# Neighbour counts of a graph: 131 ranges that follow the edges in place of 50 fixed ranges of nodes

## The chip, the cores and the metric

The kernel runs on one core of a Trainium2 chip, as one program. The metric is the device time of one launch in microseconds (us). The engines are TensorE (PE), VectorE (DVE), ScalarE (ACT), GpSimd (POOL) and SyncE (SP); SP, ACT and POOL issue the transfers.

## The reference

Four blocks run one after the other on 3,125 nodes of 256 features, with 50,000 edges sorted by destination: a two-layer graph attention, a mixture of eight experts, a graph convolution over five hops, and a slice attention. The change bears on the hops, whose matrix is made from the number of edges between each pair of nodes, with one loop per node:

```python
row = jnp.concatenate([edge_index[0], loop])
col = jnp.concatenate([edge_index[1], loop])
...
for _ in range(K):
    h = jax.ops.segment_sum(norm[:, None] * h[col], row, num_segments=n)
```

The inputs are drawn with a fixed seed. In them the sorted destinations run from 0 to 3,124, about 16 edges to a node.

## The kernel before

Nodes are padded to `NP` = 3,200 (25 blocks of 128) and edges to `EP` = 50,176, which is `ET` = 392 tiles of 128 edges. The padding edges all point from and to node 3,199. The program is a row of stages with a barrier between them: `graph_tables`, `counts`, `project_nodes`, then for each of two layers `lookup`, `edge_weights`, `aggregate`, and then `route`, `experts`, `combine_start`, `hops` and the slice stages.

`Counter` makes the 3,200 x 3,200 matrix of counts and stores it as `count_rows` in DRAM. It goes through 50 windows of 64 destination nodes; a window visits the pairs of edge tiles in which its nodes lie, 245 visits in all. For each tile a visit makes two one-hot matrices: `oh_src`, 128 edges x 1,600 (half of the sources), and `oh_dst`, 128 edges x 128 (64 destinations, twice, for the two halves). TensorE multiplies them in four pieces of 400 columns and adds into four PSUM banks; ScalarE copies the window out as 16-bit numbers (L885), and a transfer of 400 KB stores it (L913). VectorE makes both `oh_src` (L855) and one `oh_dst` (L853), ScalarE the other `oh_dst` (L874, L878). Which pairs a window visits is read from the table `window_pairs` into registers, so the visits are run-time loops (`Fori`) under run-time branches (`If`).

The first 34 windows are counted in the stage `counts`, where nothing else runs. The other 16 are counted inside `edge_weights`, four before and four after the node step in each layer; there 25 indirect gathers of POOL (L1066), and later 25 indirect scatters (L1073), lie beside them. In `experts` each expert's weights are loaded, its 512 rows multiplied twice and its result stored by POOL (L1766), which then lets VectorE write the next result. `hops` reads `count_rows` in order, 1,600 KB at a time.

Two idioms of waits matter. `Linked` makes a VectorE instruction signal a semaphore and then waits for that signal. In a written-out program the awaited value is a constant; inside a `Fori` it is worked out from the loop's register.

Of the kernel before, what the change touches and what calls it, by code (L numbers as in the profile page):

```python
# [23 lines left out]
WIN = 64  # L24
NW = NP // WIN
HALF = NP // 2
# [109 lines left out]
def graph_tables(nc, g, io):  # L136

    with ExitStack() as ctx:
# [10 lines left out]
        first_half, window_upto = s.sb("first_half", [P, P]), s.sb("window_upto", [P, NB, 2])  # L149
# [22 lines left out]
        with s.block() as block:  # L172
# [23 lines left out]
            def _(dve):  # L196
# [3 lines left out]
                link(nc.vector.tensor_copy(first_half[:, :], g.tri_upto[:, WIN - 1:WIN].to_broadcast([P, P])))  # L200
# [27 lines left out]
                with dve.Fori(0, ET // GRP // 2) as m:  # L228
# [26 lines left out]
                link(nc.vector.tensor_copy(window_upto[:, :, 1], upto[:, :]))  # L255
                link(nc.vector.tensor_tensor(t0[:, :], upto[:, :], total[:, :], ALU.subtract))
                link(nc.vector.tensor_tensor(window_upto[:, :, 0], t0[:, :], prefix[:, 128:128 + NB], ALU.add))
                link(nc.vector.tensor_copy(g.window_tiles[:, 1:NW + 1], window_upto[:, :, :].rearrange("p b k -> p (b k)")))
                link(nc.vector.tensor_scalar(g.window_tiles[:, 1:NW + 1], g.window_tiles[:, 1:NW + 1], 7, None,
                                             ALU.logical_shift_right))  # L260
                link(nc.vector.tensor_scalar(g.window_tiles[:, 1:NW + 1], g.window_tiles[:, 1:NW + 1], float(ET - 1), None,
                                             ALU.min))
                link(nc.vector.memset(g.window_tiles[:, 0:1], 0))
                link(nc.vector.tensor_scalar(g.window_pairs[:, :], g.window_tiles[:, :], 1, None, ALU.logical_shift_right))
# [16 lines left out]
            def _(pe):  # L281
# [22 lines left out]
                nc.tensor.matmul(prefix[:, 128:128 + NB], first_half[:, :], g.indeg[:, :], start=True, stop=True)  # L304
# [485 lines left out]
class Counter:  # L790
# [4 lines left out]
    BANKS = 4  # L795
    COLS = HALF // BANKS
    MAIN, EACH = 34, 4

    def __init__(self, nc, ctx, g):
        s = Space(nc, ctx, "cnt")  # L800
        self.g = g
        self.key, self.column = s.sb("key", [P, ET + 2]), s.sb("column", [P, ET])
        self.minus_first, self.minus_half = s.sb("minus_first", [P, NW]), s.sb("minus_half", [P, P])
        self.number, self.half16 = s.sb("number", [P, HALF], F16), s.sb("half16", [P, P], F16)
        self.oh = s.sb("oh", [P, 2, 2 * (HALF + P)], F16)
        self.zero16 = s.sb("zero16", [P, P], F16)
        self.lane, self.own_dst, self.own_src = s.sb("lane", [P, 1]), s.sb("own_dst", [P, 2, P], F16), s.sb("own_src", [P, WIN], F16)
        self.nodes, self.apart = s.sb("nodes", [P, 2, P]), s.sb("apart", [P, 2, P])
        self.out = [s.sb(f"out{i}", [P, HALF], F16) for i in range(2)]
        self.hot_a, self.numbered_a, self.far = s.sem("hot_a"), s.sem("numbered_a"), s.sem("far")  # L810
        self.hot, self.used, self.summed, self.read, self.stored = (
            [s.sem(f"{n}{i}") for i in range(2)] for n in ("hot", "used", "summed", "read", "stored"))
        s.arm()
        self.bank_set = [w % 2 if w < self.MAIN else 0 for w in range(NW)]
        self.turn = [self.bank_set[:w].count(self.bank_set[w]) for w in range(NW)]

    def oh_src(self, k, slot):
        return at(self.oh, slot)[:, k * HALF:(k + 1) * HALF]

    def oh_dst(self, k, slot):  # L820
        return at(self.oh, slot)[:, 2 * HALF + k * P:2 * HALF + (k + 1) * P]

    def bound(self, eng, w):

        return eng.value_load(self.g.window_pairs[0:1, w:w + 1], min_val=0, max_val=ET // 2 - 1)

    def tables_on_vector(self, dve, link, upper):
        g, column = self.g, self.column[:, :]
        link(dve.memset(self.zero16[:, :], 0.0))
        link(dve.tensor_scalar(self.half16[:, :], g.count[:, :], 0.5, None, ALU.mult))  # L830
        link(dve.tensor_scalar(self.minus_half[:, :], g.count[:, :], -0.5, None, ALU.mult))
        link(dve.tensor_scalar(self.minus_first[:, :], g.count[:, 0:NW], float(-WIN), None, ALU.mult))
        link(dve.tensor_copy(column, g.src_i[:, :]))
        link(dve.tensor_scalar(upper, column, float(HALF), None, ALU.is_ge))
        link(dve.scalar_tensor_tensor(column, upper, float(-HALF), column, ALU.mult, ALU.add))
        link(dve.tensor_scalar(column, column, float(-HALF // 2), None, ALU.add))
        link(dve.memset(self.key[:, ET:], 0.0))
        link(dve.tensor_copy(self.own_src[:, :], g.ident[:, 0:WIN]))
        for half in range(2):
            link(dve.tensor_scalar(self.own_dst[:, half, :], self.half16[:, :], self.lane[:, 0:1], 0.5 * half, ALU.subtract,  # L840
                                   ALU.is_equal))
        link(dve.scalar_tensor_tensor(self.key[:, 0:ET], upper, 0.5, g.dst_f[:, :], ALU.mult, ALU.add))

    def on_vector(self, dve, windows):

        def visit(p, w, then=None):

            found = None
            slot = (p + w) % 2
            for k in (1, 0):  # L850
                dve.wait_ge(self.used[k], after(p + w))
                if k:
                    dve.tensor_scalar(self.oh_dst(k, slot), self.half16[:, :], at(self.key, 2 * p + k),  # L853
                                      self.minus_first[:, w:w + 1], ALU.subtract, ALU.is_equal)
                dve.tensor_scalar(self.oh_src(k, slot), self.number[:, :], at(self.column, 2 * p + k), None,  # L855
                                  ALU.is_equal).then_inc(self.hot[k], 1)
                if then and k:
                    found = then()
            return found

        first = self.bound(dve, windows[0])
        for w in windows:
            last = visit(first, w, lambda: self.bound(dve, w + 1))
            with dve.If(last > first):
                with dve.Fori(first + 1, last + 1) as p:
                    visit(p, w)
            first = last

    def on_scalar(self, act, windows, whole, stores):

        def visit(p, w):
            slot = (p + w) % 2
            act.wait_ge(self.hot_a, after(p + w))
            act.activation(at(self.apart, slot), self.nodes[:, w % 2, :], ACT.Abs, bias=at(self.key, 2 * p)  # L874
# [6 lines left out]
        def evict(w):  # L881
# [5 lines left out]
            if stores:  # L887
                self.store(act, w)

        first = self.bound(act, windows[0])  # L890
        for w in windows:
# [6 lines left out]
            if two_sets:  # L898
                with act.If(last > first):
                    visit(first + 1, w)  # L900
# [1570 lines left out]
```

## Time and profile before

| | |
|---|---|
| median of three runs | 4073.5 us (4070.65 to 4082.29) |
| profiled execution, own time | 4062.7 us |
| its span | 4060.9 us, 50,571 instructions |
| busy: PE, DVE, ACT, POOL | 2569.5, 1898.1, 1058.4, 952.7 us |
| moved by DMA | 373.24 MB, mean 92 GB/s |

The span is the time from the profile's first instruction to its last. Busy times are sums over stages with different limits, so they don't say what bounds any one stage.

### The profile page before, as it was taken

What the parts mean: (1) busy time and instruction counts of PE and PEld (TensorE: products, weight loads), DVE (VectorE), ACT (ScalarE), POOL (GpSimd) and SP (SyncE); (2) the same over time, 40 slices, a digit from 0 to 9 for tenths busy, and PEclk for the clock granted to TensorE, in tenths of its full rate; (3) what the DMA queues carried; (4) which work ended last, traced back from release to release, by engine and by line L of the source; (5) the groups of instructions that cost most, each with busy time, mean ns of one, the idle gap of its engine ahead of it and who ended that gap; (6) DMA issues with size and microseconds to landing.
All of it is one profiled execution on the core that took longest, in us unless ns stands there. A gap on an engine that the chain in (4) does not pass through costs nothing. (4 is left out here: it accounts for less than half of the span.)

```text
span 4060.9 us, 50571 instructions
## 1 busy us (share of the span) xinstructions
PE 2569.5 (63%) x13057; PEld 1825.3 (45%) x13057; DVE 1898.1 (47%) x4287; ACT 1058.4 (26%) x2072; POOL 952.7 (23%) x963
## 2 busy tenths in 40 slices
PE   5488650535457716443355657669609999999677
PEld 2244330422235514331133445557508888888345
DVE  6577650783645616363333334500184444443553
ACT  6355410002201101001200000012136666665221
POOL 0000037004167760514445553110110000000000
PEclk9799975767778958656667777789859999999897
DMA  3111143211133431432133443223316555554001
GB/s 134 27 41 45 69 151 106 71 46 33 53 108 107 116 94 61 142 109 67 64 101 109 115 115 91 94 103 116 101 45 167 141 148 137 153 144 99 8 4 40
DMA packets 346125, 373.24 MB, mean 92 GB/s; under 512 B 46015, under 2 KB 302752, under 8 KB 342742
## 3 DMA queue, kind: packets, MB, share of 16 engines
q1 hardware_dynamic: 262698, 216.84, 18.1%
q0 software_dynamic: 44384, 114.75, 10.2%
q10 hardware_dynamic: 38880, 39.72, 3.0%
q8 instruction: 73, 1.20, 0.1%
q14 instruction: 90, 0.74, 0.1%
HBM read 308.84 MB, written 63.20 MB: 92 GB/s over the span
## 5 line engine op out<-in xcount | busy, mean ns | idle before, releaser
L659 POOL DMA_INDIRECT gat_ring<-hx_rows,src_i x784 | 783.4, 999 | 586.1 <-issue 229.4
L2041 PE MATMUL hop_sums<-pieces,hop_weights 128*128 128x512 f32 x3125 | 710.0, 390 | 131.4 <-ACT hop_weights L2010 131.4
L2041 PEld LDWEIGHTS hop_sums<-pieces,hop_weights 128*128 128x128 f32 x3125 | 587.4, 188 | 253.9 <-ACT hop_weights L2010 131.8
L1524 PE MATMUL agg_acc<-gat_ring,agg_oh 128*128 x976 | 309.7, 468 | 197.1 <-DVE agg_oh L1433 139.3
L2010 ACT ACTIVATE hop_weights<-hop_columns 128x640 fp32r<-128x640 f16 x625 | 404.0, 723 | 11.3 <-DMA hop_bias<-in_L_gnn_lin_b 11.3
L1524 PE MATMUL agg_acc<-agg_msg,agg_oh 128*128 x976 | 278.6, 437 | 198.4 <-issue 139.3
L784 PE MATMUL look_bank<-look_pieces,look_part 128*128 128x125 bf16 (+1 forms) x2352 | 171.7, 234 | 290.2 <-issue 203.7
L1524 PEld LDWEIGHTS agg_acc<-gat_ring,agg_oh 128*128 128x128 f32 x976 | 207.1, 229 | 294.9 <-issue 264.9
L855 DVE TENSOR_SCALAR cnt_oh<-cnt_number,cnt_column 128x1600 f16 x490 | 295.7, 633 | 67.7 <-DMA grf_edge<-in_edge_attr 44.3
L1524 PEld LDWEIGHTS agg_acc<-agg_msg,agg_oh 128*128 128x128 f32 x976 | 194.0, 212 | 280.1 <-issue 248.4
L1433 DVE TENSOR_SCALAR agg_oh<-agg_nodes,dst_f,w_cols 128x128 f32<-128x128 f32 x488 | 176.5, 406 | 302.0 <-remote 169.1
L949 PE MATMUL cnt_acc<-cnt_oh 128*128 x1352 | 259.4, 336 | 61.8 <-issue 36.2
L784 PEld LDWEIGHTS look_bank<-look_pieces,look_part 128*128 128x128 f16 x2352 | 139.4, 115 | 322.9 <-issue 249.7
L2054 DVE TENSOR_SCALAR hop_h<-hop_sums,all_dis 128x256 f32<-128x256 f32 x125 | 60.5, 484 | 343.3 <-PE hop_sums L2041 343.3
L949 PE MATMUL wts_acc<-cnt_oh 128*128 x608 | 150.6, 395 | 98.6 <-issue 86.2
L949 PEld LDWEIGHTS cnt_acc<-cnt_oh 128*128 x1352 | 130.3, 96 | 181.2 <-issue 145.4
L763 DVE TENSOR_TENSOR look_part<-look_bank,look_part 128x500 f32<-128x500 f32 (+1 forms) x154 | 95.4, 621 | 228.8 <-remote 121.1
L1436 DVE TENSOR_TENSOR agg_oh<-agg_nodes,dst_f 128x256 f32<-128x256 f32 x244 | 99.5, 421 | 214.9 <-DMA edge_w<-wts_v 89.6
L2103 POOL IOTA slc_valid<- 128x25 f32 x1 | 0.2, 163 | 781.7 <-POOLq L77 781.7
L853 DVE TENSOR_SCALAR cnt_oh<-cnt_half,cnt_key,cnt_minus_first 128x128 f16 x245 | 77.6, 317 | 214.1 <-PE cnt_acc L949 74.3
L878 ACT ACTIVATE cnt_oh<-cnt_apart,all_ones x245 | 98.4, 402 | 290.7 <-PE cnt_acc L949 114.1
L892 ACT ACTIVATE cnt_nodes<-cnt_minus_half,cnt_minus_first 128x128 f32<-128x128 f32 x50 | 19.4, 388 | 513.5 <-PEq L77 478.6
(409 smaller groups left out, 3285.0 us busy)
## 6 DMA issues: line engine op xcount, KB each, us to landing
hop_columns<-count_rows SPq DMA_DIRECT2D x60, 1600.0 KB, 7.8
look_part<-src_low SPq DMA_DIRECT2D x28, 896.0 KB
exp_w<-in_L_ffn_w SPq DMA_DIRECT2D x16, 1024.0 KB, 5.3
count_rows<-cnt_out SPq DMA_DIRECT2D x34, 400.0 KB
gat_ring<-hx_rows,src_i POOLq DMA_INDIRECT x784
hx_rows<-prj_row SPq DMA_DIRECT2D x50, 130.0 KB
agg_own<-hx_rows ACTq DMA_DIRECT2D x50, 130.0 KB
count_rows<-cnt_out ACTq DMA_DIRECT2D x16, 400.0 KB
```

Of the source, the lines that this page charges most:

```text
L659: pool.indirect_dma_start(out=self.ring[:, t % RING, :], out_offset=None, in_=self.g.hx_rows, in_offset=bass.IndirectOffsetOnAxis(ap=self. ...
L763: dve.tensor_tensor(prod[n % 2].rearrange("p (j v b) -> p j v b", j=GRP, v=V), bank[n % BANKS][:, 0:GRP * WIDE].rearrange("p (j v b) -> p ...
L784: mm = pe.matmul(bank[n % BANKS][:, k * WIDE:(k + 1) * WIDE], hot[c % 2][:, j * P:(j + 1) * P], pieces[:, piece, :], start=(piece == 0), s ...
L853: dve.tensor_scalar(self.oh_dst(k, slot), self.half16[:, :], at(self.key, 2 * p + k), self.minus_first[:, w:w + 1], ALU.subtract, ALU.is_e ...
L855: dve.tensor_scalar(self.oh_src(k, slot), self.number[:, :], at(self.column, 2 * p + k), None, ALU.is_equal).then_inc(self.hot[k], 1)
L878: act.activation(self.oh_dst(0, slot), at(self.apart, slot), ACT.Relu, scale=-2.0, bias=self.g.ones[:, 0:1]).then_inc(self.hot_a, 1)
L949: mm = pe.matmul(whole[i][:, n, 0:self.COLS], self.oh_dst(k, slot), self.oh_src(k, slot)[:, n * self.COLS:(n + 1) * self.COLS], start=Fals ...
L1433: hot = dve.tensor_scalar(oh[k][:, n, :], nodes[b % 2], at(g.dst_f, tile), at(g.w_cols, tile)[:, 0:1], ALU.is_equal, ALU.mult)
L1436: hot = dve.tensor_tensor(oh[k][:, :, :], nodes[b % 2].unsqueeze(1).to_broadcast([P, 2, P]), g.dst_f[:, bass.ds(4 * q + 2 * k, 2)].unsquee ...
L1524: mm = pe.matmul(sums, oh[k][:, n, :], moving[:, t:t + R], start=False, stop=False, skip_group_check=True)
L2010: act.activation(weights[:, q % SLOTS_W, :, :], columns[n % STAGES][:, c * GROUP:(c + 1) * GROUP, b % 2 * P:(b % 2 + 1) * P], ACT.Copy).th ...
L2041: mm = pe.matmul(sums[m % BANKS][:, :], weights[:, q % SLOTS_W, i, :], g.pieces[k % 2][:, t, :], start=(t == 0), stop=(t == NB - 1))
```

## The change

The destinations of the windows are no longer fixed. Window j covers edge tiles 3j to 3j+3 and the nodes that begin in its first three tiles; there are 131 windows, and what each does is known when the program is written. It makes up to four `dst_hot` of 128 rows (32 nodes x 4 quarters of the sources) in one VectorE instruction, three new `src_hot` of 800 columns, and two matmuls of 400 columns per tile. 67 windows are counted in `counts`, 64 in `edge_weights` (16 at each of the four places). They are stored, 200 KB each, in a new array `count_windows`.

A window has room for 32 nodes. VectorE finds on the chip whether one covers more, and if so sets `g.odd` to 1. The number of turns of a general loop, `AnyOrder`, is 1 + `g.odd` x (`ITEMS` - 1); it counts tile by tile and node range by node range, 32 nodes to a range, and scatters its sums into a part of `count_windows` of its own. `RowsInOrder`, in the stage `experts`, gathers the rows of `count_windows` in 25 blocks, from the one part or the other by `g.odd`, adds the loops of the nodes on POOL and writes `count_rows`. The padding edges are now spread over the 75 padding nodes 3,125 to 3,199. A transfer reads the last destination of every tile, from a new input `tile_last`.

```diff
-WIN = 64
-NW = NP // WIN
-HALF = NP // 2
+TRIPLE, SPAN, QUARTER = 3, 32, NP // 4
+WINDOWS = -(-ET // TRIPLE)
...
-    BANKS = 4
-    COLS = HALF // BANKS
-    MAIN, EACH = 34, 4
+    SRC, HOT, OUT = 9, 3, 3
+    BANKS = 2
+    COLS = QUARTER // BANKS
+    MAIN, EACH = 67, 16
...
+    @staticmethod
+    def tiles(j):
+
+        return range(TRIPLE * j, min(TRIPLE * j + TRIPLE + 1, ET))
...
     def on_vector(self, dve, windows):
+        for j in windows:
+            n = len(self.tiles(j))
+            if j >= self.HOT:
+                dve.wait_ge(self.summed, after(j - self.HOT + 1))
+            dve.tensor_tensor(self.dst_hot[:, j % self.HOT, 0:n, :], self.count16[:, :].unsqueeze(1).to_broadcast([P, n, P]),
+                              self.key[:, j, 0:n].unsqueeze(2).to_broadcast([P, n, P]), ALU.is_equal)
+            for t in self.tiles(j)[1 if j else 0:]:
+                if t >= self.SRC:
+                    dve.wait_ge(self.summed, after((t - self.SRC) // TRIPLE + 1))
+                made = dve.tensor_scalar(self.src_hot[:, t % self.SRC, :], self.number[:, :], self.column[:, t:t + 1], None,
+                                         ALU.is_equal)
+            made.then_inc(self.hot, 1)
...
+    def on_scalar(self, act, windows, whole, stores=True):
+        sets = len(whole)
+        for j in windows:
+            act.wait_ge(self.summed, after(j + 1))
+            if j >= self.OUT:
+                act.wait_ge(self.stored[j % self.OUT], after(16 * (j // self.OUT)))
+            act.activation(self.out[:, j % self.OUT, :].rearrange("p (n c) -> p n c", n=self.BANKS),
+                           whole[j % sets][:, :, 0:self.COLS], ACT.Copy).then_inc(self.read, 1)
             if stores:
+                self.store(act, j)
...
+            for i, t in enumerate(tiles):
+                for n in range(self.BANKS):
+                    mm = pe.matmul(whole[j % sets][:, n, 0:self.COLS], self.dst_hot[:, j % self.HOT, i, :],
+                                   self.src_hot[:, t % self.SRC, n * self.COLS:(n + 1) * self.COLS],
+                                   start=(i == 0), stop=(i == len(tiles) - 1))
+            mm.then_inc(self.summed, 1)
...
+class AnyOrder:
...
+    ITEMS = ET + NP // SPAN - 1
...
+        with dve.Fori(0, items) as i:
+            done = [0]
+
+            def step(instruction):
+                done[0] += 1
+                instruction.then_inc(self.stepped, 1)
+                dve.wait_ge(self.stepped, after(i * steps + done[0]))
+
+            step(dve.tensor_scalar(self.pick[:, :], numbers[:, :], self.tile[:, 0:1], None, ALU.is_equal))
+            for table, found in ((keys, self.key), (counter.column, self.source), (lasts, self.last)):
+                step(dve.tensor_tensor_reduce(self.junk[:, :], self.pick[:, :], table[:, :], 1.0, 0.0, ALU.mult, ALU.add,
+                                              found[:, :]))
+            step(dve.scalar_tensor_tensor(self.key[:, :], self.window[:, :], float(-4 * SPAN), self.key[:, :], ALU.mult, ALU.add))
+            dve.tensor_scalar(self.dst_hot[:, :], counter.count16[:, :], self.key[:, 0:1], None, ALU.is_equal).then_inc(self.found, 1)
+            dve.tensor_scalar(self.src_hot[:, :], counter.number[:, :], self.source[:, 0:1], None, ALU.is_equal).then_inc(self.found, 1)
+            dve.wait_ge(self.summed, after(i + 1))
+            step(dve.scalar_tensor_tensor(self.total[:, :, :], self.total[:, :, :], self.keep[:, 0:1], bank[:, :, 0:QUARTER // 2],
+                                          ALU.mult, ALU.add))
+            dve.wait_ge(self.left, after(i))
+            step(dve.tensor_copy(self.out[:, :], self.total[:, :, :].rearrange("p n c -> p (n c)")))
+            dve.scalar_tensor_tensor(self.rows[:, :], self.window[:, :], float(4 * SPAN), self.row0[:, :], ALU.mult,
+                                     ALU.add).then_inc(self.ready, 1)
+            step(dve.tensor_scalar(self.limit[:, :], self.window[:, :], float(SPAN), float(SPAN), ALU.mult, ALU.add))
+            step(dve.tensor_tensor(self.moved[:, :], self.last[:, :], self.limit[:, :], ALU.is_ge))
+            step(dve.tensor_tensor(self.window[:, :], self.window[:, :], self.moved[:, :], ALU.add))
+            step(dve.tensor_scalar(self.keep[:, :], self.moved[:, :], -1.0, 1.0, ALU.mult, ALU.add))
+            step(dve.tensor_tensor(self.tile[:, :], self.tile[:, :], self.keep[:, :], ALU.add))
+            assert done[0] == steps
...
+        with pool.Fori(0, items) as i:
+            pool.wait_ge(self.ready, after(i + 1))
+            pool.sem_inc(self.taken, 1)
+            pool.indirect_dma_start(
+                out=self.g.count_windows, out_offset=bass.IndirectOffsetOnAxis(ap=self.rows[:, 0:1], axis=0),
+                in_=self.out[:, :], in_offset=None).then_inc(self.kept, 16)
+            pool.wait_ge(self.kept, 16 * (i + 1))
+            pool.sem_inc(self.left, 1)
...
+    def on_tensor(self, pe, bank):
+        items = self.count(pe)
+        with pe.Fori(0, items) as i:
+            pe.wait_ge(self.found, after(2 * (i + 1)))
+            for n in range(2):
+                mm = pe.matmul(bank[:, n, 0:QUARTER // 2], self.dst_hot[:, :],
+                               self.src_hot[:, n * (QUARTER // 2):(n + 1) * (QUARTER // 2)], start=True, stop=True)
+            mm.then_inc(self.summed, 1)
...
+                link(dve.tensor_copy(lasts[:, :], last_i[:, :]))
...
+                link(dve.tensor_scalar(g.first4[:, 1:WINDOWS], lasts[:, TRIPLE - 1:ET - 1:TRIPLE], 4.0, 4.0, ALU.mult, ALU.add))
+                link(dve.tensor_scalar(g.first4[:, WINDOWS:], lasts[:, ET - 1:ET], 4.0, 4.0, ALU.mult, ALU.add))
...
+                c.on_vector(dve, windows)
+                link(dve.tensor_tensor(wide[:, :], g.first4[:, 1:], g.first4[:, 0:WINDOWS], ALU.subtract))
+                link(dve.tensor_scalar(wide[:, :], wide[:, :], float(4 * SPAN), None, ALU.is_gt))
+                link(dve.tensor_tensor(long[:, :], lasts[:, TRIPLE:ET:TRIPLE], lasts[:, TRIPLE - 1:ET - 1:TRIPLE], ALU.is_equal))
+                link(dve.tensor_tensor(wide[:, 0:full], wide[:, 0:full], long[:, :], ALU.add))
+                link(dve.tensor_reduce(g.odd[:, :], wide[:, :], AX, ALU.max))
+                link(dve.tensor_scalar(g.odd[:, :], g.odd[:, :], 1.0, None, ALU.min))
+                link(dve.tensor_scalar(anyhow.items[:, :], g.odd[:, :], float(anyhow.ITEMS - 1), 1.0, ALU.mult, ALU.add))
                 dve.sem_inc(ready, 1)
-                c.on_vector(dve, windows)
+                anyhow.on_vector(dve, link, c, numbers, keys, lasts, apart)
...
+class RowsInOrder:
...
+        link(dve.tensor_tensor(past, self.node4[:, :].unsqueeze(2).to_broadcast(wide),
+                               first4[:, 1:WINDOWS].unsqueeze(1).to_broadcast(wide), ALU.is_ge))
+        link(dve.tensor_tensor(past, past, skip.unsqueeze(1).to_broadcast(wide), ALU.mult))
+        link(dve.tensor_reduce(self.place[:, :], past, AX, ALU.add))
...
+        dve.scalar_tensor_tensor(self.row[:, :], self.apart[:, :], self.g.odd[:, 0:1], self.place[:, :], ALU.mult,
+                                 ALU.add).then_inc(self.placed, 1)
+
+    def on_gpsimd(self, pool, blocks):
+        for b in blocks:
+            i, turn = b % 2, b // 2
+            if turn:
+                pool.wait_ge(self.kept[i], 16 * turn)
+            pool.indirect_dma_start(
+                out=self.rows[i][:, :], out_offset=None, in_=self.windows,
+                in_offset=bass.IndirectOffsetOnAxis(ap=self.row[:, b:b + 1], axis=0)).then_inc(self.came[i], 16)
+            pool.wait_ge(self.came[i], 16 * (turn + 1))
+            own = self.rows[i][:, b * P:(b + 1) * P]
+            pool.tensor_tensor(own, own, self.own[:, :], ALU.add).then_inc(self.added, 1)
+            pool.wait_ge(self.added, after(b + 1))
+            pool.dma_start(self.g.count_rows[b * P:(b + 1) * P, :], self.rows[i][:, :]).then_inc(self.kept[i], 16)
...
-                with pool.Fori(0, NE) as e:
+                order.numbers_on_gpsimd(pool)
+                for e in range(NE):
+                    order.on_gpsimd(pool, range(4 * e, min(4 * e + 4, NB)))
                     pool.wait_ge(d_read, after(Q * (e + 1)))
                     pool.dma_start(one(out_d, e), y[:, :, :]).then_inc(y_out, 16)
                     pool.wait_ge(y_out, 16 * (e + 1))
                     pool.sem_inc(y_left, 1)
+                order.finish(pool)
...
-        g.count_rows = dram("count_rows", [2 * NP, HALF], F16)
+        g.count_rows = dram("count_rows", [NP, NP], F16)
+        g.count_windows = dram("count_windows", [WINDOWS * P + 4 * NP, QUARTER], F16)
+        g.first4, g.odd = g.sb("first4", [P, WINDOWS + 1]), g.sb("odd", [P, 1])
...
-    src, dst, ea = pad(src, EP, NP - 1), pad(dst, EP, NP - 1), pad(ea, EP)
+    src, ea = pad(src, EP, NP - 1), pad(ea, EP)
+    dst = np.concatenate([dst, (N + np.arange(EP - E) * (NP - N) // (EP - E)).astype(dst.dtype)])
...
+        "tile_last": dst.reshape(ET, P)[:, -1],
...
```

## Rows read from the trace of the kernel before

**Rows 1.** Busy time by stretch, with count; then granted clock, DMA share, GB/s.

```profile
161.00:497.00 336.00, 267.14 (x1657) 142.47 (x1657) 240.75 (x507) 186.83 (x405) 0.00 (x0) 0.99 0.11 42
...
871.00:907.00 36.00, 1.73 (x11) 0.84 (x11) 26.10 (x32) 2.41 (x6) 0.00 (x0) 0.50 0.11 34
907.00:973.00 66.00, 38.92 (x175) 17.96 (x176) 28.46 (x60) 19.45 (x41) 25.80 (x25) 0.71 0.13 45
```

**Rows 2.** Groups by line in the stage counts (161 to 497 us).

```profile
L949 PE MATMUL cnt_acc<-cnt_oh 128*128 x1352 | 259.4, 336 | 61.8 <-issue 36.2 <-DVE cnt_oh L855 25.6
...
L885 ACT ACTIVATE cnt_out<-cnt_acc 128x1600 f16<-128x1600 f32 x34 | 50.5, 1485 | 3.1 <-PE cnt_acc L923 3.1
```

**Rows 3.** Timeline of DVE in counts: start, length, what.

```profile
171.27 0.32 DVE L853 TENSOR_SCALAR cnt_oh<-cnt_half,cnt_key,cnt_minus_first 128x128 f16 x1
171.50 1.18 DVE L855 TENSOR_SCALAR cnt_oh<-cnt_number,cnt_column 128x1600 f16 x2
```

**Rows 4.** Group of the one-hot made in one instruction, in graph_tables.

```profile
L220 DVE TENSOR_TENSOR grf_oh_low<-grf_count,grf_low 128x1024 f16<-128x1024 f16 x49 | 59.9, 1222 | 23.5 <-PE grf_hist L290 23.0 <-DVE grf_edge L584 0.5
```

**Rows 5.** Timeline of DVE, instructions over 392 columns, waits on constants.

```profile
156.21 0.36 DVE L833 CAST cnt_column<-src_i 128x392 f32<-128x392 int32 x1
...
157.01 0.57 DVE L835 SCALAR_TENSOR_TENSOR cnt_column<-cnt_upper,cnt_column 128x392 f32<-128x392 f32 x1
```

**Rows 6.** Timeline of DVE in hops: a product summed into one column.

```profile
3200.86 0.42 DVE L2057 CUSTOM_DVE_ANT_0 hop_junk<-hop_h,hop_w 128x256 f32<-128x256 f32 x1 [0.19 <-DVE hop_h L2055]
3201.21 0.08 DVE L2057 DVE_READ_ACCUMULATOR2_ANT hop_dot<- 128x1 f32 x1
3201.44 0.36 DVE L2060 TENSOR_SCALAR pieces<-hop_h,all_dis 128x256 fp32r<-128x256 f32 x1
```

**Rows 7.** Timeline of DVE in the last stage, a loop with register waits.

```profile
4019.87 0.42 DVE L2377 TENSOR_TENSOR out_y<-out_acc,out_bias 128x256 f32<-128x256 f32 x1 [0.81 <-PE out_acc L2363]
4020.45 0.43 DVE L2378 TENSOR_TENSOR out_y<-out_y,x_sum 128x256 f32<-128x256 f32 x1
```

**Rows 8.** Timeline of DVE in edge_weights: one column, and a round through PE.

```profile
1048.24 0.15 DVE L1154 COPY wts_rows<-wts_u 128x1 f32<-128x1 f32 x1
...
1059.33 0.41 DVE L1100 TENSOR_TENSOR_SCAN wts_chain<-wts_turned 8x128 f32<-8x128 f32 x1
1060.28 0.17 DVE L1104 COPY wts_carry<-wts_back_ps 128x16 f32<-128x16 f32 x1 [0.53 <-PE wts_back_ps L1188]
```

**Rows 9.** Group of an addition that reads PSUM, whole span.

```profile
L2055 DVE SCALAR_TENSOR_TENSOR hop_h<-hop_sums,all_dis,hop_h 128x256 f32<-128x256 f32 x125 | 60.5, 484 | 4.5
```

**Rows 10.** Timeline of POOL and ACT in combine_start: gathers and what waits for them.

```profile
2928.00 0.95 POOL L1873 DMA_INDIRECT cst_y<-expert_out,all_slot_out  x1 [0.30 <-issue]
...
2952.79 1.46 POOL L1873 DMA_INDIRECT cst_y<-expert_out,all_slot_out  x1 [0.30 <-issue]
...
2934.12 2.10 ACT L1940 ACTIVATE cst_y<-cst_y,all_share 128x256 f32<-128x256 f32 x5 [23.17 <-DMA cst_y<-expert_out,all_slot_out]
...
2956.22 2.10 ACT L1940 ACTIVATE cst_y<-cst_y,all_share 128x256 f32<-128x256 f32 x5 [15.86 <-DMA cst_y<-expert_out,all_slot_out]
```

**Rows 11.** Indirect transfers in edge_weights, by line: first and last start.

```profile
L1066 POOL DMA_INDIRECT room<-edge_scan,seg_end x50: 943/947/1619, 912.2 to 1884.3; - x50
...
L1073 POOL DMA_INDIRECT edge_fill<-room,seg_start x50: 969/969/1377, 977.2 to 1968.2; - x50
```

**Rows 12.** Timeline of DVE: what follows the second, third and fourth counting place.

```profile
1047.24 0.97 DVE L1084 TENSOR_TENSOR_SCAN wts_u<-wts_same,room 128x392 f32<-128x392 f32 x1
...
1932.80 0.23 DVE L1130 MEMSET room<- 128x200 f32 x1
...
2018.85 0.97 DVE L1084 TENSOR_TENSOR_SCAN wts_u<-wts_same,room 128x392 f32<-128x392 f32 x1
```

**Rows 13.** Stage experts: the stretch as in rows 1; a transfer of hops.

```profile
2662.00:2919.00 257.00, 236.51 (x832) 182.39 (x832) 11.34 (x32) 52.78 (x80) 6.15 (x8) 0.96 0.29 102
...
hop_columns<-count_rows SPq DMA_DIRECT2D x60, 1600.0 KB, 7.8
```

More of the change, by code:

```diff
@@ L815, in __init__ @@
[L815 to L842, printed above, removed]
@@ L844, in on_vector @@
-    def on_vector(self, dve, windows):
[L846 to L867, printed above, removed]
@@ L909, in store @@
[L909 to L913 removed]
+        self.key, self.column = s.sb("key", [P, WINDOWS, TRIPLE + 1], F16), s.sb("column", [P, ET])
+        self.number, self.count16 = s.sb("number", [P, QUARTER], F16), s.sb("count16", [P, P], F16)
+        self.src_hot, self.dst_hot = s.sb("src_hot", [P, self.SRC, QUARTER], F16), s.sb("dst_hot", [P, self.HOT, TRIPLE + 1, P], F16)
@@ L927, in self_edges @@
-        def self_edges(i, w):
-            half, column = divmod(w * WIN, HALF)
-            for n in range(column // self.COLS, (column + WIN - 1) // self.COLS + 1):
-                lo, hi = max(column, n * self.COLS), min(column + WIN, (n + 1) * self.COLS)
-                pe.matmul(whole[i][:, n, lo - n * self.COLS:hi - n * self.COLS], self.own_dst[:, half, :],
-                          self.own_src[:, lo - column:hi - column], start=False, stop=False, skip_group_check=True)
-        first = self.bound(pe, windows[0])
@@ L936, in on_tensor @@
-        for w in windows:
-            i = self.bank_set[w]
-            pe.wait_ge(self.read[i], after(self.turn[w]))
-            edge_products(i, True)
-            self_edges(i, w)
-            last = self.bound(pe, w + 1)
-            with pe.Fori(first, last + 1) as p:
-                slot = (p + w) % 2
-                for k in (1, 0):
-                    pe.wait_ge(self.hot[k], after(p + w + 1))
-                    if not k:
-                        pe.wait_ge(self.hot_a, after(p + w + 2))
-                    for n in range(self.BANKS):
-                        mm = pe.matmul(whole[i][:, n, 0:self.COLS], self.oh_dst(k, slot),
-                                       self.oh_src(k, slot)[:, n * self.COLS:(n + 1) * self.COLS],
-                                       start=False, stop=False, skip_group_check=True)
-                    mm.then_inc(self.used[k], 1)
-            edge_products(i, False).then_inc(self.summed[i], 1)
-            first = last
+        sets = len(whole)
@@ new lines, in on_tensor @@
+        for j in windows:
+            tiles = self.tiles(j)
+            pe.wait_ge(self.hot, after(j + 1))
+            if j >= sets:
+                pe.wait_ge(self.read, after(j - sets + 1))
+            for i, t in enumerate(tiles):
[4 more added lines that the diff above has]
+            mm.then_inc(self.summed, 1)
```

195 lines of the change are left out of this document (105 added, 90 removed).

## Prediction

> **What bounds the kernel now.** I read the page's busy times and slices first, then the windows by stage, then the groups of the stage `counts` and its timeline, and last the timelines of the two layers of `edge_weights`. The reader should see that the program is a chain of stages, each with its own limit, so the change must be priced stage by stage.
>
> In `counts`, 336 us long, PE is busy 267 us and DVE 241 us at a granted clock of 0.99 [rows 1]. PE is the bound there: 1,352 matmuls take 259 us, 0.19 us each, and most of what is idle before them is issue, 36 us, and VectorE, 26 us [rows 2]. In `edge_weights` counting fills time in which POOL issues gathers or scatters, but in each place it ends later than they do [rows 1, 11, 12]. In `experts` PE is busy 237 of 257 us, 32 us per expert, and POOL only 6 us [rows 13].
>
> **First, which path the changed kernel takes.** This decides everything, and it can be worked out from the code and the inputs. The flag `g.odd` is set if any of the 131 windows spans over 32 nodes, and `wide` compares the window limits `first4` in units of a quarter node with 4 x 32 = 128. Windows 0 to 129 are regular. In the inputs each spans 21 to 28 nodes: 384 edges at 16 per node give 24. The last, window 130, has two tiles, 390 and 391. Its start is the last destination of tile 389 (edge 49,919 of the sorted list), 3,120, plus one: 3,121. Its end is the last destination of tile 391, which is padding, 3,199, plus one: 3,200. It spans 3,200 - 3,121 = 79 nodes, and 4 x 79 = 316 is over 128. Spreading the padding over 75 nodes doesn't help, since it is the whole stretch of padding nodes that lies in this one window. So `g.odd` = 1 and `AnyOrder` makes 1 + 490 = 491 turns: 392 tiles plus 99 steps to the next range. That it is meant for other graphs changes nothing: the test includes padding nodes.
>
> **One turn of the general loop.** Its instructions depend on each other, on VectorE mostly, so a turn costs the sum. All but three wait for their own end with a value from the loop's register. A wait on a constant leaves 0.04 us between two instructions (0.36 us long, then a start 0.40 us later; this is [rows 5] with one instruction of the same length between the two shown). Where the value is from a register, start follows start by 0.58 us for a 0.42 us instruction, so the gap is 0.16 us [rows 7]. I take 0.17. In order:
> - `pick`, 392 columns: 0.36 [rows 5] + 0.17 = 0.53 us.
> - Three products summed to a column. For 256 columns the next instruction starts 0.58 us later, with a constant wait [rows 6]. 136 more columns cost 0.14 us by the slope between 256 columns (0.42) and 392 (0.57) [rows 5, 6], and the register wait 0.13 more: 0.85 each, 2.55 us.
> - `key`, one column: 0.15 [rows 8] + 0.17 = 0.32 us.
> - The two one-hots. 128 columns occupy 0.23 us from start to start. Two of 1,600 columns take 1.18 us, 0.59 each [rows 3]; if 0.17 of it is fixed, 800 columns take 0.38. Together 0.61 us.
> - The round through PE. VectorE to PE to VectorE with two small transposes takes 0.53 us [rows 8]. Two matmuls of 400 columns take 0.38 us at 2.4 GHz [rows 2]. A stretch with PE hardly busy has a granted clock of 0.50 [rows 1], 1.2 GHz, so 0.77 us here, against some 0.1 for the small ones; with a register wait on both sides 1.4 us.
> - `total`, 800 columns from PSUM: 256 take 0.48 [rows 9], 544 more at 1.1 ns are 0.57; 1.05 + 0.17 = 1.22 us.
> - The copy of 800 columns to 16 bit: 392 take 0.36 [rows 5] and one column 0.15 [rows 8], so 0.54 ns a column: 0.58 + 0.17 = 0.75 us.
> - `rows`: 0.18 us. Five steps on one column: 5 x 0.32 = 1.6 us. The turn of the loop: 0.2 us, of the size of the gap before the first instruction of a visit.
>
> The sum is 0.53 + 2.55 + 0.32 + 0.61 + 1.4 + 1.22 + 0.75 + 0.18 + 1.6 + 0.2 = 9.36 us; 491 turns make 4,596 us. Lower bound: constant-like gaps (12 x 0.13 less) and PE at 0.8 us give 7.2 us, 3,535 us in all. Upper bound: gaps of 0.3 us, the copy at one column per ns (0.4 more) and 0.3 more for PE give 11.6 us, 5,696 us. I take the sum, since the gap comes from a row with the same kind of wait.
>
> POOL's half of a turn lies beside it. An indirect transfer is issued in 1.0 to 1.5 us and lands 2.0 us (2954.25 to 2956.22) to 5.2 us (2928.95 to 2934.12) later [rows 10], 3 to 7 us with the signals. VectorE asks for its end only before the next copy, some 8.3 us after the issue (the turn without the copy and `rows`), so it is hidden; the cover is about 1.5 us at the worst.
>
> **The rest.** `counts`: a window costs VectorE one instruction of 512 columns (1,024 take 1.22 [rows 4], so 0.65 from start to start) and three of 0.38, 1.8 us, and PE 8 x 0.19 + 0.3 for its wait, 1.8 us; ScalarE half of 1.49 [rows 2]. 67 windows x 1.85 = 124 us, with 8 us more for tables, flag and loading the count, in place of 336: -204 us. Bounds: -230 (1.5 us a window) and -110 (PE at 1.2 GHz, 3.3 us a window).
>
> `edge_weights`: 16 windows x 1.85 = 30 us would end before POOL's 25 transfers do in each place. The four places end 25, 26, 45 and 38 us after what POOL allows (973 against 912 + 24 x 1.29 + 4; 1047 against 977 + 24 x 1.27 + 14; 1933 against 1888; 2019 against 1981) [rows 1, 11, 12]. That would be -134 us. But the stores double (16 x 200 KB for 4 x 400) beside the same gathers; I take -80, bounds 0 and -134.
>
> `experts`: each of 25 blocks gathers 819 KB and stores as much. At 1,600 KB in 7.8 us [rows 13] a block moves in 4 us plus 2 to 5 to land [rows 10], 1.3 to issue, 0.4 for the addition, 1 to issue the store: 9 to 12 us, some 40 for four, then the expert's store and its wait, 4 us: 44 against 32 us per expert. Six such rounds exceed by 12 each, less what the last two experts (one block between them) recover, with some 10 us for making the row numbers: +60 us. Bounds: 0 if it is all hidden, and +150 if 66 MB go at 160 GB/s. The rest of the program, `hops` too, reads the same layout as before.
>
> **The sum.** 4,060.9 + 4,596 - 204 - 80 + 60 = 8,433 us of span; 1.8 us lie around the span of the profiled execution. It was 10.8 us under the median of the runs, so I add that: 8,446 us.
>
> **Rivals.**
> - A. The flag is 0 and the loop makes one turn, about 15 us with its start and last store. Then 4,060.9 - 204 - 80 + 60 + 15 + 12.6 = 3,864 us, faster. It decides if the last window counts as 32 nodes or fewer. For it speaks only that I may misread the test; against it stands the arithmetic above. Chance 0.03; about no change, with flag 0 and the costs of `experts` at their upper bound and no gain in `edge_weights` (some 4,050 us), 0.01.
> - B. The loop stalls on its own code at each turn. The waits named "issue" before the matmuls of `counts` are 36 us over 169 visits in 34 small loops, 0.2 us each [rows 2], which speaks against it; but this body is longer, some 50 instructions on VectorE. With 3 us a turn: 8,446 + 1,473 = 9,919 us. Chance 0.08.
> - C. The transfer becomes the limit: if it takes over 8.3 us from issue to signal, it sets the turn. At 12 us to the signal, a turn is 12 + 0.9 = 12.9 us: 8,446 + 491 x 3.5 = 10,165 us. The longest landing in the rows is 5.2 us. Chance 0.04.
> - D. Gaps hidden, a turn of 7.2 us: 8,446 - 1,061 = 7,385 us. Chance 0.12.
>
> On B the Trainium skill (Runtime: NRT & Kernel Launch, Instruction fetch mechanics) says that a taken branch whose target lies outside the two code pages held forces a fetch before the engine goes on. By it, a body that straddles a page edge could stall at each turn, and one that doesn't would not stall at all. In this trace the loops of `counts` show no such wait; whether one of them straddles an edge it doesn't show.
>
> **Chances and range.** My forecast, a turn near 9.4 us, has 0.72. The range for 8 in 10 runs from D's 7,385 to about 9,650 (the loop's upper bound alone gives 9,546, with `experts` at its upper bound 9,636). Faster by over 0.3% 0.03, within 0.3% (about what a measurement of this kernel tells from no change) 0.01, slower 0.96.
>
> **What would show it.** The profile after should have 491 records of every instruction of `AnyOrder`, a stage `counts` with 67 windows in some 124 us and then some 4,600 us of repeating turns on VectorE with PE busy under a tenth at a clock of 0.50, and 25 indirect gathers beside `experts`. 1 record of each would be A; a wait for the transfer before the copy C; a wait "issue" of microseconds once a turn B. I am wrong if the last window isn't wider than 32 by the kernel's test, or if small dependent instructions cost other than 0.32 us.

## The result and the profile after

The changed kernel takes 7283.06 us (median of 10 runs, 7258.97 to 7331.04) against 4077.09 us, a ratio of 1.7875 (1.7833 to 1.7918). The direction and the cause were as forecast, but the time is 102 us under the range's lower end and 1,163 us under the forecast. The profiled execution took 7308.5 us, 25 us over the median; its span is 7306.7 us.

The page's slices come first; each of the 40 stands for 183 us.

```profile
PE   4511111111111111111112447263455775599977
...
DVE  5877777777777777777762767154433511644454
ACT  4200000000000000000000011010100011566632
...
PEclk8755555555555555555556769585677787799987
...
GB/s 94 77 28 29 28 28 29 29 28 29 28 28 29 28 29 28 29 28 28 29 47 137 58 78 113 110 66 129 104 115 111 92 228 186 113 145 144 145 27 25
```

Half of the execution is one uniform stretch in which ScalarE does nothing and PE has a granted clock of half its speed. The windows answer gives the stages `counts` before the loop, the loop, and `experts`, with columns as in [rows 1]:

```profile
155.00:270.00 115.00, 102.63 (x532) 47.70 (x533) 113.90 (x284) 55.02 (x66) 0.00 (x0) 0.95 0.32 118
273.00:3800.00 3527.00, 416.76 (x982) 64.67 (x982) 2641.85 (x8838) 0.00 (x0) 475.73 (x491) 0.50 0.08 28
5874.00:6167.00 293.00, 244.40 (x832) 186.00 (x832) 23.30 (x41) 52.77 (x80) 56.34 (x85) 0.92 0.64 230
```

The 67 windows are done in some 112 us (160 to 272), with VectorE busy nearly all the time; the 34 larger windows of the kernel before took 336 us [rows 1]. Then 491 turns take 3,526 us. One whole turn, from the timeline of all engines:

```profile
2003.89 0.15 DVE L908 TENSOR_SCALAR cnt_keep<-cnt_moved 128x1 f32<-128x1 f32 x1
2004.07 0.16 DVE L909 TENSOR_TENSOR cnt_tile<-cnt_tile,cnt_keep 128x1 f32<-128x1 f32 x1
2004.19 0.97 POOL L917 DMA_INDIRECT count_windows<-cnt_item_out,cnt_item_rows  x1 [6.21 <-DVE cnt_item_rows L903]
2004.62 0.42 DVE L891 TENSOR_SCALAR cnt_pick<-cnt_numbers,cnt_tile 128x392 f32<-128x392 f32 x1 [0.39 <-DVE cnt_tile L909]
2005.08 0.57 DVE L893 CUSTOM_DVE_ANT_0 cnt_junk<-cnt_pick,cnt_keys 128x392 f32<-128x392 f32 x1
2005.57 0.08 DVE L893 DVE_READ_ACCUMULATOR2_ANT cnt_item_key<- 128x1 f32 x1
2005.69 0.57 DVE L893 CUSTOM_DVE_ANT_0 cnt_junk<-cnt_pick,cnt_column 128x392 f32<-128x392 f32 x1
...
2006.91 0.16 DVE L895 SCALAR_TENSOR_TENSOR cnt_item_key<-cnt_window,cnt_item_key 128x1 f32<-128x1 f32 x1
2007.11 0.25 DVE L896 TENSOR_SCALAR cnt_item_dst_hot<-cnt_count,cnt_item_key 128x128 f16<-128x128 f16 x1
2007.27 0.42 DVE L897 TENSOR_SCALAR cnt_item_src_hot<-cnt_number,cnt_item_src 128x800 f16<-128x800 f16 x1
...
2007.75 0.85 PE L928 MATMUL cnt_apart<-cnt_item_src_hot,cnt_item_dst_hot 128*128 128x400 f16 x2 [6.33 <-DVE cnt_item_src_hot L897]
2008.64 1.05 DVE L899 SCALAR_TENSOR_TENSOR cnt_total<-cnt_total,cnt_keep,cnt_apart 128x800 f32<-128x800 f32 x1 [0.94 <-PE cnt_apart L928]
2009.81 0.58 DVE L902 CAST cnt_item_out<-cnt_total 128x800 f16<-128x800 f32 x1
2010.42 0.16 DVE L903 SCALAR_TENSOR_TENSOR cnt_item_rows<-cnt_window,cnt_row 128x1 int32<-128x1 f32 x1
...
2011.81 0.42 DVE L891 TENSOR_SCALAR cnt_pick<-cnt_numbers,cnt_tile 128x392 f32<-128x392 f32 x1 [0.39 <-DVE cnt_tile L909]
```

From `pick` to `pick` it is 7.19 us, and VectorE waits in three places: 0.94 us for PE, 0.39 us at the turn of the loop, and 0.12 us between `total` (L899) and the copy (L902), where two waits stand in a row, one for `total` and one for the transfer. Elsewhere the next instruction starts 0.03 or 0.04 us after the last one ends, one-column instructions every 0.18 to 0.20 us. Over the whole span the groups say the same: the wait for PE is 463.6 us in 491 turns.

The 0.12 us are not the transfer's. They are there in the first turn, ahead of which no transfer was issued, and are 0.11 to 0.13 us in all 491. In four turns, 113 turns apart, POOL issues its transfer 2.75 us late, and the copy keeps its time:

```profile
1094.84 0.97 POOL L917 DMA_INDIRECT count_windows<-cnt_item_out,cnt_item_rows  x1 [8.96 <-issue]
1097.76 0.58 DVE L902 CAST cnt_item_out<-cnt_total 128x800 f16<-128x800 f32 x1
```

So the transfer had signalled its end within 2.9 us of the start of its issue. Why POOL is late in those four turns isn't known.

Where the rest went, from the first transfer of each stage on SP (before, after):

| part | before | after | change |
|---|---|---|---|
| to the start of the first `project_nodes` | 496.6 | 3808.4 | +3311.8 |
| of which the loop | none | 3525.6 | -213.8 without it |
| `edge_weights`, from the store of the scans to that of the weights, both layers | 173.2 + 184.7 | 124.0 + 134.0 | -99.9 |
| the rest of layer 1, `aggregate` above all | 520.2 | 529.0 | +8.8 |
| `experts` | 258.1 | 292.6 | +34.5 |
| everything else | 2428.1 | 2418.7 | -9.4 |

The column of changes adds up to 3,245.8 us (the line of the loop is part of the one above it), the difference of the spans.

### The profile page after: what moved, and what is told of

It reads as the page before. It is cut to its first block and busy times, and to the rows that moved or that the text cites. A ratio compares the mean times of both kernels' runs of the same rounds, so it can differ in the third digit from the quotient of the medians.

```text
span 7306.7 us, 64207 instructions
## 1 busy us (share of the span) xinstructions
PE 2776.3 (38%) x12665; PEld 1769.9 (24%) x12665; DVE 4417.7 (60%) x12925; ACT 890.6 (12%) x1613; POOL 1496.5 (20%) x1532
## 5 line engine op out<-in xcount | busy, mean ns | idle before, releaser
L928 PE MATMUL cnt_apart<-cnt_item_src_hot,cnt_item_dst_hot 128*128 128x400 f16 x982 | 416.8, 528 | 3109.0 <-DVE cnt_item_src_hot L897 3109.0
L917 POOL DMA_INDIRECT count_windows<-cnt_item_out,cnt_item_rows x491 | 476.2, 970 | 3169.3 <-DVE cnt_item_rows L903 3133.5
L928 PEld LDWEIGHTS cnt_apart<-cnt_item_src_hot,cnt_item_dst_hot 128*128 128x128 f16 x982 | 64.7, 111 | 3460.8 <-DVE cnt_item_src_hot L897 3460.8
L899 DVE SCALAR_TENSOR_TENSOR cnt_total<-cnt_total,cnt_keep,cnt_apart 128x800 f32<-128x800 f32 x491 | 514.1, 1047 | 463.6 <-PE cnt_apart L928 463.6
L1595 PE MATMUL agg_acc<-agg_msg,agg_oh 128*128 x976 | 271.4, 428 | 213.8 <-issue 133.0
L891 DVE TENSOR_SCALAR cnt_pick<-cnt_numbers,cnt_tile 128x392 f32<-128x392 f32 x491 | 208.2, 424 | 191.2 <-DVE cnt_tile L909 190.1
L902 DVE CAST cnt_item_out<-cnt_total 128x800 f16<-128x800 f32 x491 | 283.4, 577 | 59.7
L893 DVE CUSTOM_DVE_ANT_0 cnt_junk<-cnt_pick,cnt_keys 128x392 f32<-128x392 f32 x491 | 278.9, 568 | 16.9
L893 DVE CUSTOM_DVE_ANT_0 cnt_junk<-cnt_pick,cnt_column 128x392 f32<-128x392 f32 x491 | 278.4, 567 | 17.1
L893 DVE CUSTOM_DVE_ANT_0 cnt_junk<-cnt_pick,cnt_lasts 128x392 f32<-128x392 f32 x491 | 278.3, 567 | 17.0
L749 DVE TENSOR_TENSOR look_part<-look_bank,look_part 128x500 f32<-128x500 f32 (+1 forms) x154 | 95.4, 621 | 228.8 <-remote 184.7
```

The lines of the kernel that those rows point to most:

```text
L891: step(dve.tensor_scalar(self.pick[:, :], numbers[:, :], self.tile[:, 0:1], None, ALU.is_equal))
L893: step(dve.tensor_tensor_reduce(self.junk[:, :], self.pick[:, :], table[:, :], 1.0, 0.0, ALU.mult, ALU.add, found[:, :]))
L899: step(dve.scalar_tensor_tensor(self.total[:, :, :], self.total[:, :, :], self.keep[:, 0:1], bank[:, :, 0:QUARTER // 2], ALU.mult, ALU.add))
L902: step(dve.tensor_copy(self.out[:, :], self.total[:, :, :].rearrange("p n c -> p (n c)")))
L917: pool.indirect_dma_start(out=self.g.count_windows, out_offset=bass.IndirectOffsetOnAxis(ap=self.rows[:, 0:1], axis=0), in_=self.out[:, :] ...
L928: mm = pe.matmul(bank[:, n, 0:QUARTER // 2], self.dst_hot[:, :], self.src_hot[:, n * (QUARTER // 2):(n + 1) * (QUARTER // 2)], start=True, ...
```

## The experiments

**The cause: padding in the last window.** One edit makes the flag 0, another caps the row numbers of the padding nodes beyond it, and a third lets the gather see the windows' part alone.

```diff
-    ... (N + np.arange(EP - E) * (NP - N) // (EP - E))
+    ... (N + np.arange(EP - E) * 28 // (EP - E))
...
+        link(dve.tensor_scalar(self.place[:, :], self.place[:, :], float(WINDOWS * SPAN - 1), None, ALU.min))
...
-        self.windows = g.count_windows.rearrange("(n a) c -> n (a c)", a=4)
+        self.windows = g.count_windows.rearrange("(n a) c -> n (a c)", a=4)[0:WINDOWS * SPAN, :]
```

> The changed kernel, but with the padding edges on 28 padding nodes (3,125 to 3,152) in place of 75, so that the last window spans 32 nodes and the flag is 0. The row numbers of the other padding nodes are capped at the last row of the windows, and the gather reads the windows' part of the array alone (the general loop's part is not reachable). The theory, that the flag was set by the padding nodes in the last window and the loop's 491 turns of 7.18 us are the whole loss: one turn, 7283 - 490 x 7.18 = 3,765 us, some 0.924 of the kernel before. A rival, that something else in the changed kernel costs as much as it gives (the loop's code being there, the rows ordered beside the experts): 4,000 us or more. A second rival, that another window is wide as well: still near 7,280 us.

Measured: 3778.67 us, 0.9263 (0.9228 to 0.9298) of the kernel before. That is 14 us from the first theory's 3,765 and far from both rivals. The same counting, with the loop at one turn, is 7% faster than before. The cap and the narrower gather cost or give next to nothing: the stage `experts`, where both are, takes 294.0 us here and 292.6 us in the changed kernel. Which edges the padding nodes get is the whole difference between a gain of 7% and a loss of 79%.

**Is the loop a plain chain?** On that kernel, the number of turns is set by hand:

```diff
-   link(dve.tensor_scalar(anyhow.items[:, :], g.odd[:, :], float(anyhow.ITEMS - 1), 1.0, ALU.mult, ALU.add))
+   link(dve.tensor_scalar(anyhow.items[:, :], g.odd[:, :], 0.0, 246.0, ALU.mult, ALU.add))
```

> The kernel with padding on 28 nodes, with the number of turns of the general loop set to 246 by hand. If the turns are a plain serial chain, the time is that of the kernel with one turn plus 245 x 7.18 = 1,759 us, some 5,524 us, with the repeating record of the long loop. If a turn's cost depended on the state (the transfers queuing up, or only turns that move data of real nodes costing that much), it would be off that line by over 2%.

Measured: 5536.82 us in one run, 1,758 us over the kernel with one turn, for 245 turns 7.18 us each. Its transfers run from 280.7 to 2039.6 us, the same pace:

```profile
L917 POOL DMA_INDIRECT count_windows<-cnt_item_out,cnt_item_rows x246: 962/969/1137, 280.7 to 2039.6; - x123
```

**The loop at one turn.** The calls of `AnyOrder` on VectorE, POOL and PE are taken out.

```diff
-                anyhow.on_vector(dve, link, c, numbers, keys, lasts, apart)
...
-                pool.wait_ge(ready, after(1))
-                anyhow.on_gpsimd(pool)
...
-                pe.wait_ge(ready, after(1))
-                anyhow.on_tensor(pe, apart)
```

> The kernel with padding on 28 nodes, without the general loop at all (the test for wide windows stays, its result is used by nothing but the choice of rows). The one turn that is always made ends the stage counts; its tables, start and turn took some 9 us in the long run's trace (271.4 to 280.5), and the last stores run beside it for some 4 us. So I expect the stage counts 8 to 14 us shorter and the time lower by as much, which one run can't show but the trace can. If the loop's presence costs nothing, the stage's end stays within 3 us.

The stage after `counts` starts its first transfer at 276.3 us in place of 288.1: 11.7 us, inside the expected 8 to 14. The one run took 3761.24 us, which alone would show nothing. The loop kept for other graphs costs 0.3% of this kernel when it makes its one turn only; the test for wide windows stays in both kernels and isn't in that figure.

**What a wait on a register costs.** In the prediction I read 0.16 us between two additions in the last stage [rows 7] as the price of such a wait. Two edits of the kernel before, each run once:

```diff
-  dve.tensor_tensor(y[i][:, :], y[i][:, :], at(a.x, b), ALU.add).then_inc(made[i], 1)
+  dve.tensor_tensor(y[i][:, :], y[i][:, :], a.x[:, 0, :], ALU.add).then_inc(made[i], 1)
```

> The kernel before, where in the last stage's loop the second addition (the residual) reads block 0 always in place of the block of the loop's register (so the residual is that of the wrong block). In the kernel before, 0.16 us lie between the end of the first addition and the start of the second. My prediction took this gap to be the price of a wait whose value comes from a register. If so, it stays at 0.16 us here. If it is the price of working out the second addition's address after the wait, it falls to 0.03 or 0.04 us.

```diff
-                pairs(dve, body)
+                body([(b, b % 2, b // 2) for b in range(NB)])
```

> The kernel before, where the last stage's VectorE part is written out without a loop: neither waits nor addresses come from registers. Both theories expect the gap between the two additions to fall to 0.03 or 0.04 us; if it stays at 0.16 us, it comes from something else in this stage, such as reading what was just written.

VectorE's timeline with the fixed block, still in the loop with its register wait:

```profile
4041.24 0.42 DVE L2377 TENSOR_TENSOR out_y<-out_acc,out_bias 128x256 f32<-128x256 f32 x1 [0.94 <-PE out_acc L2363]
4041.70 0.43 DVE L2378 TENSOR_TENSOR out_y<-out_y,x_sum 128x256 f32<-128x256 f32 x1
```

and written out:

```profile
4040.81 0.42 DVE L2377 TENSOR_TENSOR out_y<-out_acc,out_bias 128x256 f32<-128x256 f32 x1 [0.84 <-PE out_acc L2363]
4041.27 0.43 DVE L2378 TENSOR_TENSOR out_y<-out_y,x_sum 128x256 f32<-128x256 f32 x1
```

Start follows start by 0.46 us in both, at each of the 25 blocks. In the kernel before it is 0.57 to 0.60 us at the 24 blocks inside the loop, [rows 7] being one of them, and 0.46 us at the last block, which `pairs` writes out behind the loop. So the 0.12 us belong to the address that comes from a register, not to the wait. The general loop has waits on registers at each step and not one address from a register, and behind a single wait its gaps are 0.03 or 0.04 us. That the wait's value is worked out while the instruction ahead still runs, and the address only after the wait, fits both; it was not tried by itself.

Two waits on registers in a row do cost something. Before the copy the loop's gap is 0.12 us. In `hops` of the kernel before, where no value comes from a register, L2065 also stands behind two waits, and its gap is 0.04 us:

```profile
3201.84 0.48 DVE L2061 SCALAR_TENSOR_TENSOR pieces<-hop_h,all_dis,pieces 128x256 fp32r<-128x256 f32 x1
3202.36 0.48 DVE L2065 SCALAR_TENSOR_TENSOR x_sum<-hop_h,hop_gate,x_sum 128x256 f32<-128x256 f32 x1
```

That the second value is worked out only once the first wait is over would explain the 0.08 us between the two; it was not tried either.

**What ordering the rows costs.** On the kernel with 28 padding nodes, without `RowsInOrder`:

```diff
-                    order.on_gpsimd(pool, range(4 * e, min(4 * e + 4, NB)))
...
-        counts = g.count_rows.rearrange("(t p) n -> p t n", p=P)
+        counts = g.count_windows.rearrange("(n a) c -> n (a c)", a=4)[0:NP, :].rearrange("(t p) n -> p t n", p=P)
```

> As the kernel with padding on 28 nodes, but the rows are not put in order: the stage experts has its loads, matmuls and stores alone, and the hops read the first 3,200 rows of the windows as they lie, without loops of the nodes (the sums of the hops are of other rows; every transfer and matmul of the hops is as before). The theory, that ordering the rows gives back 34.5 us of the stage experts (292.6 against 258.1 us between its first transfer and that of the next stage): 3,765 - 35 = 3,730 us. The rival, that the experts' stage was longer for another reason: within 10 us of the kernel with padding on 28 nodes.

Measured: 3741.0 us, 0.918 (0.9154 to 0.9206), against 0.9263 with the ordering. The difference is 38 us by the medians, and `experts` falls from 294.0 to 256.5 us in the profiles. In the changed kernel POOL's timeline shows why it isn't hidden:

```profile
5896.62 1.01 POOL L1058 DMA_INDIRECT exp_count_row<-count_windows,exp_row  x1 [0.31 <-issue]
5902.66 0.42 POOL L1063 TENSOR_TENSOR exp_count_row<-exp_count_row,exp_own 128x128 f16<-128x128 f16 x1 [5.03 <-DMA exp_count_row<-count_windows,exp_row]
5903.38 0.58 POOL L1065 DMA_DIRECT2D count_rows<-exp_count_row  x1 [0.30 <-POOL exp_count_row L1063]
5904.27 1.00 POOL L1058 DMA_INDIRECT exp_count_row<-count_windows,exp_row  x1 [0.30 <-issue]
```

The second block takes 7.6 us, 5.0 of them waiting for its own gather; the 25 take 6.6 to 11.6 us, 8.1 on average. Four of them and the expert's store with its wait make 39 us from the fourth expert on; PE needs 30.

**Latency or bandwidth?** First the blocks are dealt out evenly:

```diff
-                    order.on_gpsimd(pool, range(4 * e, min(4 * e + 4, NB)))
+                    order.on_gpsimd(pool, range(3 * e, 3 * e + 3 if e < NE - 1 else NB))
```

> As the kernel with padding on 28 nodes, with the 25 blocks of rows dealt out 3 to each expert and 4 to the last, in place of 4 to each of the first six and 1 to the seventh. If what lengthens the experts is that POOL's 4 blocks (7.5 to 9 us each) and the store with its wait (6 us) take 39 us where an expert needs 30 us of PE, then three blocks take 31 us, and the stage falls from 293 to some 268 us: 3,740 us. If it is the bandwidth, 230 GB/s in this stage, the total moved is the same and the stage stays within 8 us of 293.

The stage takes 284.0 us, neither 268 nor within 8 of 293. The experts now follow each other every 30 to 31 us, as without ordering, but the last expert has four blocks ahead of its store, and 58 us pass from the last load of a bias to the next stage, against 36 without ordering. Its time is 3766.98 us (median of six runs, 3732.53 to 3798.20), 0.9254 (0.9218 to 0.9289), not to be told from 0.9263. Then each gather is issued one block ahead:

```diff
+        def gather(b):
+            i, turn = b % 2, b // 2
+            if turn:
+                pool.wait_ge(self.kept[i], 16 * turn)
+            pool.indirect_dma_start(
+                out=self.rows[i][:, :], out_offset=None, in_=self.windows,
+                in_offset=bass.IndirectOffsetOnAxis(ap=self.row[:, b:b + 1], axis=0)).then_inc(self.came[i], 16)
         for b in blocks:
             i, turn = b % 2, b // 2
+            if b == 0:
+                gather(0)
+            if b + 1 < NB:
+                gather(b + 1)
             pool.wait_ge(self.came[i], 16 * (turn + 1))
```

> As the kernel with even blocks, with each block's gather issued before the block ahead of it is added to and stored, in the two buffers that are there. In the kernel with even blocks the stage experts takes 284.0 us; a block's gather lands 5 to 7 us after its issue, and POOL waits for it each time, so a block takes 7.6 us and more. If POOL's serial chain is the bound, two gathers or stores in flight shorten it and the stage goes to some 262 us, near the 256.5 us without ordering. If the bandwidth is the bound (237 GB/s over the stage), the gathers land later by as much and the stage stays above 278 us. The time is the stage's gain off about 3,767 us.

The stage takes 265.7 us and moves 254 GB/s. It was POOL's chain, not the bandwidth, that held it at 284.0 us. In the windows answers of the even blocks and of the gathers ahead:

```profile
2307.00:2591.00 284.00, 237.07 (x832) 182.24 (x832) 23.48 (x42) 52.76 (x80) 56.22 (x85) 0.93 0.66 237
```

```profile
2376.00:2641.00 265.00, 236.09 (x832) 182.22 (x832) 23.48 (x42) 52.76 (x80) 56.28 (x84) 0.96 0.71 254
```

PE is busy 89% of the stage, 83% before the edit. Yet the whole time is 3802.94 us, 0.9278 (0.9241 to 0.9315): no gain to be seen, with the kernel before at 4103 us beside it, and at 4081 us beside the other kernels. In its profile the code from the weights' store to the next layer, which the edit doesn't touch, took 532.4 us, and 480.8 us with even blocks. That swing of 52 us covers the 18 us. So the three whole versions with several runs each beat the kernel before by 7% and the changed one by far more; among them no winner is shown. The one without the ordering, at 0.918, isn't a whole kernel.

## Why the prediction was right in kind and wrong in size

- **The path: right.** The flag is set by window 130 and its 79 nodes, and the loop makes 491 turns; the trace has 491 records and the kernel with 28 padding nodes has one. Rival A fell with it.
- **The turn: wrong, 9.36 us for 7.19.** This is the step that failed. From start to start, in the turn shown above:

  | term | forecast | measured |
  |---|---|---|
  | `pick` | 0.53 | 0.46 |
  | three products | 2.55 | 1.83 |
  | `key` | 0.32 | 0.20 |
  | two one-hots | 0.61 | 0.58 |
  | round through PE | 1.4 | 0.95 |
  | `total`, up to the copy | 1.22 | 1.17 |
  | copy | 0.75 | 0.61 |
  | `rows` | 0.18 | 0.08 |
  | five steps and the turn of the loop | 1.8 | 1.31 |

  The largest error is the wait gap, which I read from [rows 7] and took as 0.17 us. Ten of the twelve gaps are 0.04 us, which makes 1.3 of the 2.17 us. The one before the copy is 0.12 us, and the last lies in the 0.39 us at the turn of the loop, for my 0.37. So a dependent instruction on one column costs 0.20 us and not 0.32, which I had named as a sign of being wrong. I chose the row with the same kind of wait and did not see that its second instruction also has an address from the register.
- **The round through PE: 1.4 forecast, 0.95 measured.** The clock is 0.50 as forecast, and the two matmuls show 0.85 us for my 0.77. Only 0.1 us lies around them, where I had allowed some 0.6 for signals and two register waits.
- **The products: a second row misread.** Without the gap's error my 0.85 us is 0.72; measured are 0.61. In [rows 6] the next instruction starts 0.15 us after the read of the accumulator ends, in the loop 0.04 us. In `hops` an instruction of its own that raises a semaphore (`dve.sem_inc`) stands between the two, and in front of L2057, where another one stands, the gap is 0.19 us. The loop has none. So part of what I took for the product's length was most likely that instruction; no run takes it out.
- **The lower bound: right partly by luck.** 7.2 us, my rival D with a chance of 0.12, is the measured turn. Its main reason holds: the gaps are those of constant waits. But it took 1.56 us off for the gaps and 0.6 us for PE's round, where 1.35 and 0.45 us were to be had, and it left out the 0.33 us of the products.
- **POOL hidden: right.** From issue to the copy there are 5.6 us (2004.19 to 2009.81), less cover than my 8.3, and in the four late turns 2.9 us were enough; I had put issue and landing at 3 to 7 us. Rival C fell.
- **Rival B, the code's own stalls:** 1.1 us of issue waits before `pick`, once in 491 turns. The Trainium skill (Runtime: NRT & Kernel Launch, Instruction fetch mechanics) ties the stall to a branch target outside the pages held; by that rule the loop's start lay inside them here. The trace shows only that each of the turns takes 7.17 to 7.25 us.
- **`counts`: -204 forecast, -214 measured.** A window takes 1.62 us on VectorE, not 1.8: the three one-hots of 800 columns take 1.01 us (162.56 to 163.57 in its timeline) for my 1.14.
- **`edge_weights`: -80 forecast, -100 measured**, between the value and its bound of -134. In both layers' first place VectorE now waits 15 to 16 us for the gathers, and in the second place of the first layer 18 us for the scatters, so counting is hidden entirely there; in the second layer's last place it still waits up to 15.7 us at a time behind stores.
- **`experts`: +60 forecast, +34.5 measured.** A block takes 8.1 us on average, under my 9 to 12, and the first four results follow each other close to PE's pace (31 to 32 us); the mechanism, POOL's chain in front of each expert's store, was right.
- **The sum** then misses by 1,126 us of span, 1,070 of them the loop. The other 37 us up to 1,163 come from the last step: I took the median as 10.8 us over the profiled execution, as it was before, and it lies 25.4 us under it. Rival A's price, 3,864 us for a flag of 0, was 85 us too high against the kernel with 28 padding nodes, mostly by the same errors in `counts`, `edge_weights` and `experts`.

Left open: why the stretch after the weights' store varies (481 to 532 us in the profiled executions of kernels with the same code there), and whether more buffers would end the last waits in `edge_weights`; neither was tried.

## What to carry to other kernels

Where a kernel chooses its path by a test on the data, work the test out for the inputs at hand, padding included, before pricing either path: here 75 nodes that nobody reads decided everything. A fallback in a serial loop costs its whole dependent chain each turn, here 7.2 us x 491, so a test that is too strict is worth more care than the fast path. And when a gap is read off a row, look at everything in that instruction that the new one doesn't have.

## What the hardware showed unexpectedly

- On VectorE a single wait on a semaphore with a value from the loop's register adds nothing over a constant one (0.04 us gap in both), while an operand address from that register, behind a wait, adds 0.12 us. Behind two register waits in a row the gap is 0.12 us.
- An indirect transfer of 200 KB (128 rows) was issued and had signalled its end within 2.9 us, in a stretch where the DMA engines are 8% busy.
- Two interleaved indirect gathers and stores beside the experts' loads reach 254 GB/s over a stage of 265 us; the kernel before had 102 GB/s there [rows 13], and PE's work took the same 236 us in both.
